# Moving the context half of a second attention layer across a two-layer transformer kernel

**Profile.** How to read it: one execution, slowest core, us unless ns; L and a number is a source line. 1 busy time by engine, 2 the same in 40 slices (tenths; PEclk the granted TensorE clock), 3 DMA queues, 4 the chain that set the end, 5 groups by cost and what they waited for, 6 DMA issues and landing times.

```text
span 842.2 us, 15885 instructions
## 1 busy us (share of the span) xinstructions
PE 694.3 (82%) x5376; PEld 515.6 (61%) x5376; DVE 455.5 (54%) x1262; ACT 333.0 (40%) x682; POOL 397.9 (47%) x490
## 2 busy tenths in 40 slices
PE   4999899898897419999962699999999799999930
PEld 2556666666665319888862555555544699999930
DVE  2477667678777436666654566666544232332323
ACT  2234434444543203222212356666653344444410
POOL 4123153655655744666661256655645145455430
PEclk9999999999999559999995589999999899999975
DMA  8521011011010166887734111100103767777637
GB/s 218 147 42 9 4 20 22 21 28 22 23 26 25 35 167 194 238 238 233 233 131 115 36 45 39 35 23 22 33 23 85 231 214 222 233 240 227 208 105 219
DMA packets 98871, 93.30 MB, mean 111 GB/s; under 512 B 49480, under 2 KB 82504, under 8 KB 98184
## 3 DMA queue, kind: packets, MB, share of 16 engines
q1 hardware_dynamic: 89704, 73.53, 32.4%
q0 software_dynamic: 9088, 18.76, 6.4%
HBM read 70.15 MB, written 24.83 MB: 113 GB/s over the span
## 4 chain that ended last, share of the span: by engine, by line
PE 61%; DVE 14%; issue 7%; POOL 7%; ACT 5%; DMA 4%; SPq 1%; POOLq 0%; DVEq 0%; ACTq 0%
PE pair L1129 24%; PE bank L1392 12%; PE bank L1129 8%; PE pair L1132 5%; POOL xs_sorted L474 4%; PE bank L1132 3%; DVE sm L932 3%; DVE smax L928 3%; PE bank L1438 2%; PE bank L1247 2%; DMA yg<-y_tok 2%; ACT xa L572 2%; PE bank L1232 2%; POOL rstd L461 1%; PE bank L1172 1%
## 5 line engine op out<-in xcount | busy, mean ns | idle before, releaser
L552 POOL DMA_INDIRECT y_tok<-ysb,xr x156 | 149.5, 958 | 143.8 <-DVE ysb L856 118.9
L474 POOL DMA_INDIRECT xs_sorted<-xa,slot_i x128 | 130.8, 1022 | 83.9 <-DVE slot_i L798 51.4
L1129 PE MATMUL pair<-xT,w_all 128*128 128x256 f32 x624 | 151.5, 386 | 5.5 <-DVE xT L836 3.7
L1129 PEld LDWEIGHTS pair<-xT,w_all 128*128 128x128 f32 x624 | 114.4, 193 | 21.3 <-issue 4.3
L1392 PEld LDWEIGHTS bank<-w_all,hT 128*128 128x128 f32 x936 | 116.5, 192 | 4.3 <-issue 0.4
L1392 PE MATMUL bank<-w_all,hT 128*128 128x128 f32 x936 | 117.0, 275 | 0.2 <-DVE hT L844 0.2
L681 ACT ACTIVATE hT<-pair,w_all 128x256 f32<-128x256 f32 x156 | 65.5, 471 | 84.9 <-PE pair L1129 84.0
L836 DVE COPY xT<-bank 128x256 f32<-128x256 f32 x78 | 33.1, 424 | 117.2 <-PE bank L1132 116.8
L677 ACT ACTIVATE hg<-pair,w_all 128x256 f32<-128x256 f32 x78 | 32.8, 471 | 111.8 <-PE pair L1129 111.8
L928 DVE TENSOR_REDUCE smax<-pair 128x8 f32<-128x616 f32 x64 | 50.3, 787 | 38.8 <-PE pair L1129 38.7
L1129 PE MATMUL bank<-xeT_all,w_sh 128*128 128x512 f32 x128 | 69.5, 625 | 0.0
(11 more groups left out here) (172 smaller groups left out, 1095.7 us busy)
## 6 DMA issues: line engine op xcount, KB each, us to landing
w_all<-in_w SPq DMA_DIRECT2D x39, 578.0 KB, 4.2
w_all<-in_w SPq DMA_DIRECT2D x39, 450.0 KB, 4.0
xr<-xs_sorted SPq DMA_DIRECT2D x78, 130.0 KB, 3.0
yg<-y_tok SPq DMA_DIRECT2D x32, 256.0 KB, 3.4
xs_sorted<-in_pads SPq DMA_DIRECT2D x30, 130.0 KB, 3.0
y_tok<-ysb,xr POOLq DMA_INDIRECT x156
xs_sorted<-xa,slot_i POOLq DMA_INDIRECT x128, 2.4
out<-x_sb SPq DMA_DIRECT2D x8, 256.0 KB, 2.4
```

The source lines that it names most:

```text
L474: g.indirect_dma_start(xs_dram[l], bass.IndirectOffsetOnAxis(ap=slot_i[:, i:i + 1], axis=0), xa[:, GT * c + j // TOPK, j % TOPK, :], None) ...
L552: g.indirect_dma_start(y_dram[l], bass.IndirectOffsetOnAxis(ap=xr[u % NXR][:, t, P:P + 1].bitcast(I32), axis=0), ysb[u % NYB][:, t, :], None)\
L1129: return mm(out_, l_, r_, start=True, stop=True)
```

**Starting point.**

| what | value |
| --- | --- |
| time before, median of 3 runs | 845.82 us (844.57 to 856.38) |
| the profiled execution, its own time | 844.04 us |
| its span in the profile | 842.2 us |
| PE busy | 694.3 us (82%) |
| VectorE (DVE) busy | 455.5 us (54%) |
| ScalarE (ACT) busy | 333.0 us (40%) |
| GpSimd (POOL) busy | 397.9 us (47%) |
| mean share of busy DMA engines, GB/s | 111 GB/s mean over the span |

**Task.**

```python
x = x + L0_xattn(layernorm(x), ctx, ctx, ...)      # ordinary softmax attention, 16 heads
x = x + L0_ffn(layernorm(x), ...)                  # 8 experts, top 2, silu gate
x = x + L1_xattn(layernorm(x), ctx, ctx, ...)      # below
x = x + L1_ffn(layernorm(x), ...)                  # 8 experts, top 2, and 2 shared experts

def L1_xattn(x, y, Wq, bq, Wk, bk, Wv, bv, Wp, bp):
    q = softmax(heads(x @ Wq.T + bq), axis=-1)
    k = softmax(heads(y @ Wk.T + bk), axis=-1)     # from the context y alone
    v = heads(y @ Wv.T + bv)                       # from the context y alone
    k_cumsum = k.sum(axis=-2)
    D_inv = 1.0 / (q * k_cumsum).sum(axis=-1)
    kv = einsum('bhnd,bhne->bhde', k, v)           # from the context y alone
    out = q + einsum('bhnd,bhde->bhne', q, kv) * D_inv
    return out @ Wp.T + bp
```

**Change tried.** The context units are cut in three. Keys, shift, exponential and values of units 0 and 1 are placed at the first run-down step of `attention0`, those of 2 and 3 at the fourth and fifth run-down steps, and those of 4 to 7 behind the last one. They use PSUM banks 0 to 3 in turn, each unit has its own key buffer (`wide` and `hS`, which `attention0` no longer needs then), and the values go straight to the unit's place in `kvm_all`. The sums, the reciprocal and the scaling (which moves from GpSimd to VectorE) are done one step per block in the first 24 blocks of `routed(0)`. The products run behind the last block, 4 matmuls of 128 x 129 for a unit in place of 16 of 32 x 33, and VectorE masks them from there. The PE waits for the values of all units (`cx_v`) before the first block, and for all `kvm_ready` before `attention1`. The small product with the value bias (`bv_done`) moves from the end of the run-down to its fifth step.

The diff, cut to the changed lines and the line ahead of each:

```diff
 NVP = len(value_pieces())
+CX_FIRST, CX_MID, CX_LAST = range(2), range(2, 4), range(4, NGRP)
...
         rdx = sb("rdx", [P, GT * P])
-        cxk = sb("cxk", [P, GT * P])
-        cxv = [sb(f"cxv{i}", [P, GT, NG, 33]) for i in range(2)]
...
         hS = [sb(f"hS{i}", [P, GT * P]) for i in range(4)]
+        cxk = wide + hS
...
             return w_all[0:NK, at:at + GT * P]
...
+        def kvm(g):
+            return kvm_all[:, g * GT * KVC:(g + 1) * GT * KVC].rearrange("p (t c) -> p t c", t=GT)
...
             for i in range(2):
-                g.memset(cxv[i][:, :, :, 32:33], 1.0).then_inc(S("pool_const"), 1)
+                g.memset(kvm_all[:].rearrange("p (t c) -> p t c", t=NT)[:, i::2, P:P + 1], 1.0).then_inc(S("pool_const"), 1)
...
                     last.then_inc(S("kblk_ready"), 1)
...
-                def context_scale(u):
-                    pool.wait_ge(S("cx_rec"), u + 1)
-                    cx = cxk[0:NK, :].rearrange("p (h d) -> p h d", d=DH)
-                    g.tensor_tensor(cx, cx, cxm[0:NK, 2, :].unsqueeze(2).to_broadcast([NK, GT * H, DH]), ALU.mult)\
-                        .then_inc(S("cx_soft"), 1)
...
                                       cst[:, K_H16:K_H4].unsqueeze(1).to_broadcast([P, NT, H])).then_inc(S("kvm_const"), 1)
-                    if live(v):
-                        context_scale(v)
...
                 act.wait_ge(S("cx_vals"), g + 1)
-                after(act, S("kvp_done"), g - 1)
-                copy_out(cxv[g % 2][0:NK, :, :, 0:32], bank[7][0:NK, :].rearrange("k (t r d) -> k t r d", t=GT, r=NG))\
+                copy_out(kvm(g)[0:NK, :, 0:P], bank[2 + g % 2][0:NK, :].rearrange("k (t d) -> k t d", t=GT))\
...
                 act.wait_ge(S("cx_sub"), g + 1)
-                s_.activation(cxk[0:NK, :], cxk[0:NK, :], ACT.Exp).then_inc(S("cx_exp"), 1)
+                s_.activation(cxk[g][0:NK, :], cxk[g][0:NK, :], ACT.Exp).then_inc(S("cx_exp"), 1)
...
                         kept_turned(v - 2)
+                    if T == NT + 1:
+                        for g in CX_FIRST:
+                            context_exp(g)
+                            context_values(g)
...
                         input_turned(v + 1)
-                    if s == 3 and live(v + 1):
-                        context_values(v + 1)
...
                         exps(T, (2, 3))
-                    if s == 0 and live(v):
-                        context_exp(v)
+                for g in (*CX_MID, *CX_LAST):
+                    context_exp(g)
+                    context_values(g)
...
                         gated(u)
+                    if l == 0 and u < 3 * NGRP:
+                        context_soft(*divmod(u, 3))
...
             def context_shift(g):
...
-                k = heads(bank[7][0:NK, :])
-                top_ = cxm[0:NK, 0, :]
+                k = heads(bank[g % 2][0:NK, :])
                 dve.wait_ge(S("cx_keys"), g + 1)
-                link(v.reduce_max(top_, k, AX.X))
-                after(dve, S("kvp_done"), g)
-                v.tensor_tensor(heads(cxk[0:NK, :]), k, top_.unsqueeze(2).to_broadcast([NK, GT * H, DH]),
+                after(dve, S("cx_sub"), g)
+                link(v.reduce_max(cxm[0:NK, 0, :], k, AX.X))
+                v.tensor_tensor(heads(cxk[g][0:NK, :]), k, cxm[0:NK, 0, :].unsqueeze(2).to_broadcast([NK, GT * H, DH]),
...
-            def context_sums(g):
-                dve.wait_ge(S("cx_exp"), g + 1)
-                after(dve, S("cx_soft"), g)
-                link(v.reduce_sum(cxm[0:NK, 1, :], heads(cxk[0:NK, :]), AX.X))
-                v.reciprocal(cxm[0:NK, 2, :], cxm[0:NK, 1, :]).then_inc(S("cx_rec"), 1)
+            def context_soft(g, step):
+                cx = heads(cxk[g][0:NK, :])
+                if step == 0:
+                    dve.wait_ge(S("cx_exp"), g + 1)
+                    after(dve, S("cx_soft"), g)
+                    link(v.reduce_sum(cxm[0:NK, 1, :], cx, AX.X))
+                if step == 1:
+                    link(v.reciprocal(cxm[0:NK, 2, :], cxm[0:NK, 1, :]))
+                if step == 2:
+                    v.tensor_tensor(cx, cx, cxm[0:NK, 2, :].unsqueeze(2).to_broadcast([NK, GT * H, DH]), ALU.mult)\
+                        .then_inc(S("cx_soft"), 1)
...
             def context_kept(g):
-                kv = kvm_all[:, g * GT * KVC:(g + 1) * GT * KVC].rearrange("p (t c) -> p t c", t=GT)
-                got = bank[6][:, 0:GT * 33].rearrange("p (t c) -> p t c", c=33)
+                got = pairs[g % 2][:].rearrange("p (b c) -> p b c", b=2)[:, :, 0:2 * (P + 1)]\
+                    .rearrange("p b (t c) -> p b t c", t=2)
+                kv = kvm(g).rearrange("p (b t) c -> p b t c", b=2)
                 dve.wait_ge(S("kvp_done"), g + 1)
-                v.tensor_tensor(kv[:, :, 0:P].rearrange("p t (r d) -> p t r d", r=NG),
-                                got[:, :, 0:32].unsqueeze(2).to_broadcast([P, GT, NG, 32]),
-                                cst[:, K_BD:K_H16].rearrange("p (r d) -> p r d", r=NG).unsqueeze(1)
-                                .to_broadcast([P, GT, NG, 32]), ALU.mult)
-                v.tensor_tensor(kv[:, :, P:P + H], cst[:, K_H16:K_H4].unsqueeze(1).to_broadcast([P, GT, H]),
-                                got[:, :, 32:33].to_broadcast([P, GT, H]), ALU.mult).then_inc(S("kvm_ready"), 1)
+                v.tensor_tensor(kv[:, :, :, 0:P], got[:, :, :, 0:P],
+                                cst[:, K_BD:K_H16].unsqueeze(1).unsqueeze(1).to_broadcast([P, 2, 2, P]), ALU.mult)
+                v.tensor_tensor(kv[:, :, :, P:P + H],
+                                cst[:, K_H16:K_H4].unsqueeze(1).unsqueeze(1).to_broadcast([P, 2, 2, H]),
+                                got[:, :, :, P:P + 1].to_broadcast([P, 2, 2, H]), ALU.mult).then_inc(S("kvm_ready"), 1)
...
                         logits(v_ - 2)
-                    if s == 1 and live(v_):
-                        context_sums(v_)
...
                         inverse_sums(v_ - 1)
-                    if s == 0 and live(v_):
-                        context_shift(v_)
...
                         output(v_ - 1)
-                    if s == 2 and live(v_):
-                        context_kept(v_)
...
                     second_window(v_, s)
+                    if T == NT:
+                        for g in CX_FIRST:
+                            context_shift(g)
+                    if T == NT + GT:
+                        for g in CX_MID:
+                            context_shift(g)
+                        v.tensor_copy(rden[:], qk_col[:, 3:4].to_broadcast([P, P])).then_inc(S("bv_wide"), 1)
...
                 block_list(0)
-                v.tensor_copy(rden[:], qk_col[:, 3:4].to_broadcast([P, P])).then_inc(S("bv_wide"), 1)
+                for g in CX_LAST:
+                    context_shift(g)
...
             routed(0)
+            for g in range(NGRP):
+                context_kept(g)
...
             def context_values(g):
-                pe.wait_ge(S("qT_ready"), g + 1)
+                after(pe, S("cx_v"), g - 1)
...
                     at = (GT * g + t) * NK
-                    last = one(bank[7][0:NK, t * P:(t + 1) * P], ctx_all[:, at:at + NK], wv1)
+                    last = one(bank[2 + g % 2][0:NK, t * P:(t + 1) * P], ctx_all[:, at:at + NK], wv1)
...
             def context_keys(g):
-                pe.wait_ge(S("cx_v"), g + 1)
-                if g == 0:
-                    pe.wait_ge(S("bias_in0"), 32)
-                mm(bank[7][0:NK, :], ones_row[:, 0:NK], bias[0:1, 3, :].unsqueeze(1).to_broadcast([1, GT, P]),
+                after(pe, S("cx_sub"), g - 1)
+                mm(bank[g % 2][0:NK, :], ones_row[:, 0:NK], bias[0:1, 3, :].unsqueeze(1).to_broadcast([1, GT, P]),
...
                     at = (GT * g + t) * NK
-                    last = mm(bank[7][0:NK, t * P:(t + 1) * P], ctx_all[:, at:at + NK], wk1,
+                    last = mm(bank[g % 2][0:NK, t * P:(t + 1) * P], ctx_all[:, at:at + NK], wk1,
...
                 pe.wait_ge(S("cx_soft"), g + 1)
-                after(pe, S("rdx_ready"), g)
-                after(pe, S("kvm_ready"), g)
+                after(pe, S("kvm_ready"), g - 1)
                 for t in range(GT):
-                    for gr in range(NG):
-                        r = slice(32 * gr, 32 * gr + 32)
-                        last = one(bank[6][r, t * 33:(t + 1) * 33], cxk[0:NK, t * P + 32 * gr:t * P + 32 * gr + 32],
-                                   cxv[g % 2][0:NK, t, gr, :])
+                    at = t // 2 * 512 + t % 2 * (P + 1)
+                    last = one(pairs[g % 2][:, at:at + P + 1], cxk[g][0:NK, t * P:(t + 1) * P],
+                               kvm(g)[0:NK, t, 0:P + 1])
...
                     after(pe, S("lg_ready0"), u)
-                    pe.wait_ge(S("kvm_ready"), u + 1)
...
                 def keys(u):
-                    after(pe, S("cx_sub"), u)
+                    after(pe, S("qT_ready"), u)
...
                     pe.wait_ge(S("o_ready0"), u + 1)
```

(33 more changed lines are left out.)

**Forecast.** The prediction took the PE together with VectorE to bound the steady units of attention0. From 845.8 us it took 28 saved there and added 10 for run-down, last four units and blocks: 828 us, range 818 to 839.

**After the run.** The edit saved 3.1% of the run time.

| | before | after |
| --- | --- | --- |
| median, same chip, 4 runs each | 848.43 us (844.57 to 856.38) | 822.59 us (822.20 to 829.98) |
| the profiled execution, its own time | 844.04 us | 822.33 us |
| its span in the profile | 842.2 us | 820.5 us |
| mean granted clock of TensorE | 0.914 | 0.931 |
| PE busy | 694.3 us | 696.7 us |

The ratio of the times is 0.9686, with a 95% interval of 0.9607 to 0.9765: faster by about 3%. The engines do nearly as much work as before; it only lies elsewhere. (With a fourth execution the median of the kernel before is 848.43 us; that of its first three was 845.82.) So the question is which stretches became shorter.

A forecast was written before the change was run, and what follows sets the result against it.

The forecast's parts named there:

- The prediction's way to a slower kernel: Steady steps bound by scores and subtraction: 8 us saved in all, run-down loses 12, blocks 3; ends at 853 us.
- The steady units: In attention0, a unit takes 27.3 us, 3.5 less, so eight units save 28 us.
- The mechanism: In steady units, PE loses context matmuls; VectorE loses steps between subtractions that the next scores await, as in idle 1.58 us.
- The run-down: Behind attention0's steady units, keys and values of units 0 to 3 delay a serial chain: 2 us first pair, 4 second.
- The last four units: Under the scatter and first row loads, but the first block waits for all values: 3 us.
- The blocks: Context steps in the expert blocks have VectorE slack and cost perhaps 1 us.
- The products behind the last block: They fall into a gap of almost 17 us without PE work before the results arrive, and cost nothing.

**Why the prediction was right, and where it was off.**

**The main cause.** The change took the kernel from 848.43 to 822.59 us because it took PE work and VectorE work out of eight steady units of the first attention, in which both lie in one series. A unit at full clock went from 30.68 to 27.39 us. With the PE work alone put back it took 29.40 us, with the VectorE work alone 28.86 (at clocks of 0.99 and 0.98, so a few tenths of each are clock), with both 30.69, and the whole kernel then took 857.43 us. The prediction's way to a slower kernel, in which the ping-pong of scores and subtraction bounds the unit and only 1 us is saved in each, is refuted by that: the unit follows the work on either engine.

**The steady units, forecast at 27.3 us each and 28 us in all: right.** They take 27.4 us. The stretch up to the last reciprocal of these units shrank by 33.4 us in the profiles; about 5.3 of them are clock, mainly because two units of before ran at a granted clock of 0.90 and 0.91. The mechanism was right as well: the PE's idle time behind VectorE's sums went from 1.58 to 0.45 us, and it came back as 1.56 us with VectorE's work alone. The shares are 2.0 us for the PE's 3.3 us of work and 1.5 us for VectorE's 2.8: neither comes back whole.

**The run-down, forecast at 6 us for the first two pairs of units: right in sum.** The stretch grew by 7.4 us. The first pair cost 1.7 us (15.09 to 16.76 from the last reciprocal to the slots of the unit before last), where 2 had been forecast. The second cost 5.7, where 4 had been forecast: its four groups of key matmuls took 1.91 to 1.93 us each at half the clock, 7.7 in all. The input of the next step was ready at 254.50 us, but the PE came to it 2.9 us later, and the pair's values then took another 3.2. With the second pair, units 2 and 3, left out exactly 5.7 us of the serial chain were gone.

**The last four units, forecast at 3 us because the first block waits for all values: wrong.** They cost almost nothing. From the last slots to the first block's up matmuls it is 18.15 us before and 18.37 after. In the profile of after the first block did wait for the last values, by which its first matmuls began 17.10 us behind the last slots for 16.42 before:

```profile
287.51 0.41 PE L1139 MATMUL bank<-cst,xr 128*128 128x128 f32 x2 [1.97 <-ACT kvm_all L564]
288.54 0.41 PE L1139 MATMUL bank<-cst,xr 128*128 128x128 f32 x2 [0.61 <-DVE xT L833]
288.78 1.89 PE L1136 MATMUL pair<-xT,w_all 128*128 128x256 f32 x8
```

In five other kernels that have these four units at the same place, with work put back or left out elsewhere, the PE was through with them earlier and waited for the rows instead, by 3.4 to 4.8 us, and the up matmuls began 17.6 to 18.8 us behind the last slots.

The stretch up to the second block even became 1.4 us shorter in this pair of profiles: the first block's eight up matmuls took 1.89 us in after, where those of before took 3.59, at half the clock. The PE of before had waited 10.62 us for the first rows, that of after 1.97. The Trainium skill, "TensorE: Matmul & The Clock Gate", section "What's actually happening", says that "the default state is throttled, and activity releases the throttle"; these two durations agree with that. But it is no steady gain of the change: in those five other kernels, with waits of 3.4 to 4.8 us, the same eight matmuls took 2.84 to 3.62 us.

**The blocks, forecast at 1 us: too small for this pair of profiles, with the cause open.** From the second block to the first addition of results the time grew by 5.6 us. 1.2 of these lie in the first load of results, 4.57 us for 3.36 in the chain of waits; in the five other kernels with the products at the same place it took 3.33 to 3.93 us. The rest is in the blocks: from the second block's up matmuls to the end of the last down product they took 117.9 us before and 122.3 after. Leaving out VectorE's 24 steps in the blocks (sums, reciprocals and scaling) gave 119.4 us, but four other kernels that keep such steps, one of them for six units only, took 118.9, 120.4, 121.3 and 123.0, so the spread is as large as the effect, and no cost of the steps is shown.

**The products behind the last block, forecast at nothing: right, but into a shorter gap than was read.** The prediction took a row at 428.43 us for the last down product of before, and so counted almost 17 us without PE work up to the arrival of results at 446.09. The last down product of before came later:

```profile
435.00 1.13 PE L1392 MATMUL bank<-w_all,hT 128*128 128x128 f32 x8 [0.23 <-DVE hT L844]
453.55 1.09 PE L1132 MATMUL pair<-cst,hT 128*128 128x128 f32 x4 [17.41 <-ACT hT L572]
```

So the gap up to the results was 10.0 us. The PE itself idled for 17.41, as VectorE, ScalarE and GpSimd work on the results first. The products ran from 412.99 to 421.34 us, VectorE's masks until 422.20, and the results arrived at 424.32. They cost nothing, with about 2 us to spare.

So the forecast saving of 18 us (828 us) stands against 21.7 in the profiles and 25.8 by the medians (822.59 us). In the profiles the steady units gave 5.4 us more than forecast, nearly all of it clock, the last four units 3 us and the warm start of the blocks 1.4, while the run-down took 1.4 and the blocks 4.6 more. Errors of both signs have cancelled in part, and the clock and the warm start belong to these two executions: that the sum came as close as it did is partly luck.

**What to carry to other kernels.**

When two engines hand a buffer back and forth in every step, work that is unrelated to the handover is paid on both of them, even where each shows idle time: price such filler on each engine apart, by putting it back alone. Move it to a stretch where a third party (here scatter and loads) sets the pace, and not between the steps of a serial run-down, where the PE is slow: there four groups of matmuls that had cost about 1 us each cost 1.9. Of what is moved, the place matters more than the amount: the products took 8.2 us for 3.7 before (eight times 0.46), and cost nothing. Before a gap is used, find its start in the timeline of the engine itself: a chain of waits names only the pieces that released something, and not the last piece of work.

**What the runs showed of the hardware.**

The granted clock of TensorE fell in single steady units of about 30 us, in which the PE was busy some nine tenths of the time and waited at most 1.6 us at a time for VectorE. In one execution of before two units were at 0.90 and 0.91. With VectorE's work alone put back three were at 0.86, 0.94 and 0.85, and with the PE's work alone three at 0.94 to 0.95. With both kinds of work back five units in a row were at 0.99 to 1.00, between one at 0.95 and a last stretch at 0.87. Nor does it need any work put back: in two kernels with the steady units of after, one without the block steps and one without the second pair, two units each were at 0.90 to 0.92. Against the same unit at or near full clock such a unit took up to 3.8 us more. No run ties this to the amount of work on either engine. It is likely a part of the spread of before, whose 19 runs in one series took 838.58 to 854.98 us at mean clocks of 0.895 to 0.921; how large a part is not shown.
